# Two-layer graph kernel: first layer's neighbour sums in 512-column matmuls, with its row work re-staged

## The edit

The first layer's sums go into all 512 columns of the accumulator, the high part of z into the first 256 and the low part into the last, with one matmul for each block; VectorE adds the two halves. `turn` is split so that its second half stands between units 1 and 2 of the sums. ScalarE makes the floats of the last unit (`last_unit`), copies the words of a tile ahead of most of the bytes of the next, and writes the row's high part (`row_high`). The shift that was computed and added after the normalisation is folded into scale and bias (`norm_shift` on GpSimd, one operation in `row`), for which the four vectors of the dot products are adjusted once (`fold_vectors`). The row has two buffers, its low part and two of the dots are done one tile later, and the rows are stored at another place of the DMA queue. Each spilled chunk is stored in four pieces. Step 0 of block 0 stands ahead of the row of tile 30, and further late row work moves to later steps. In the ending the bias matmul is of two rows in fp32r, gates are formed two tiles at a time, and three residual additions move to GpSimd.

```diff
+MEAN = -16.0
 FOLD = -1.0 / 240.0
...
+TILE0 = 4
 AGGR0 = 3
...
                 sp.dma_start(x1_dram[rows_of(nt, t), :], x1p[:, i, :].bitcast(F32)).then_inc(s_x1out[i], 16)
 
-            def spill(k):
+            def spill(k, piece):
                 sp.wait_ge(s_word, 2 * TPB * (k + 1))
-                sp.dma_start(spill_dram[k], adjw[:, slot_of(k), :, :].rearrange("p a n -> p (a n)"))\
+                groups = slice(piece * NG // PIECES, (piece + 1) * NG // PIECES)
+                words = slice(piece * NG // PIECES * CHUNK, (piece + 1) * NG // PIECES * CHUNK)
+                sp.dma_start(spill_dram[k][:, words], adjw[:, slot_of(k), groups, :].rearrange("p a n -> p (a n)"))\
                     .then_inc(s_spill, 16)
 
             def stream(m, t):
                 if there(m):
                     raw_in(m, t)
-                if there(m - 5):
-                    tile_out(m - 5, (t - 5) % TPB)
+                if there(m - 4):
+                    tile_out(m - 4, (t - 4) % TPB)
                 if there(m - 1):
                     tile_in(m - 1, (t - 1) % 4)
                 for k in range(SPILL):
-                    if isinstance(m, int) and m == TPB * (k + 1) + 2:
-                        spill(k)
+                    for piece in range(PIECES):
+                        if isinstance(m, int) and m == TPB * (k + 1) + 2 + piece:
+                            spill(k, piece)
 
...
             xs_in(1, 1)
-            for m in range(NT + 1, NT + 3):
-                stream(m, m % TPB)
+            stream(NT + 1, 1)
             xs_in(2, 2)
+            stream(NT + 2, 2)
+            xs_in(3, 3)
+            xs_in(4, 4)
             stream(NT + 3, 3)
-            xs_in(3, 3)
-            stream(NT + 4, 0)
...
+            def norm_shift(m, i):
+
+                pool.wait_ge(s_c0, TILE0 * m + AGGR0)
+                past(pool)
+                pool.tensor_scalar(shift[:, i:i + 1], mv[:, i, 0:1], MEAN, u[:, i, ONES:ONES + 1], ALU.mult, ALU.add)\
+                    .then_inc(s_shift, 1)
+                norm_scale(i, s_c0, TILE0 * m + AGGR0, s_rstd0, m)
+                pool.wait_ge(s_shift, 2 * m + 1)
+                pool.wait_ge(s_rstd0, 2 * m + 2)
+                past(pool)
+                pool.tensor_scalar(shift[:, i:i + 1], shift[:, i:i + 1], rstd[:, i:i + 1], SHIFT, ALU.mult, ALU.mult)\
+                    .then_inc(s_shift, 1)
+
             def fix(m, i):
...
+                    norm_shift(m - 2, t % 2)
+                if there(m - 3):
+                    fix(m - 3, (t - 3) % 2)
                 if there(m):
                     degrees(m, t)
-                if there(m - 2):
-                    norm_scale(t % 2, s_c0, TILE0 * (m - 2) + AGGR0, s_rstd0, m - 2)
-                if there(m):
                     own_z(m, t)
-                if there(m - 2):
-                    fix(m - 2, t % 2)
...
                             norm_scale(t % 2, s_mv, p * TPB + t + 1, s_rstd1, p * TPB + t)
             last = (NB - 1) * TPB
-            pool.memset(ones4[:, :], 1.0).then_inc(s_one4, 1)
+            pool.wait_ge(s_em, NB * NT)
+            pool.memset(ones4[0:2, :], 1.0).then_inc(s_one4, 1)
+            pool.tensor_scalar(bias_hi[0:2, :], bgB[0:2, :], 1.0, 0.0, ALU.mult, ALU.add).then_inc(s_one4, 1)
+            pool.wait_ge(s_one4, 2)
+            pool.tensor_tensor(bias[0:2, :], bgB[0:2, :], bias_hi[0:2, :].bitcast(F32), ALU.subtract)\
+                .then_inc(s_one4, 1)
+            pool.tensor_scalar(onesr[0:2, :], ones4[0:2, :], 1.0, 0.0, ALU.mult, ALU.add).then_inc(s_one4, 1)
+            pool.wait_ge(s_one4, 4)
+            pool.tensor_scalar(bias[0:1, :], bias_hi[0:1, :].bitcast(F32), 1.0, 0.0, ALU.mult, ALU.add).then_inc(s_one4, 1)
...
-                pool.tensor_scalar(xe4[:, t, D:2 * D], xe4[:, t, D:2 * D], 0.5, None, ALU.add).then_inc(s_xl4, 1)
+                pool.tensor_tensor(xe4[:, t, 0:D], xe4[:, t, 0:D], xe4[:, t, D:2 * D], ALU.add).then_inc(s_xl4, 1)
                 pool.wait_ge(s_xl4, 2 + t)
-                pool.tensor_tensor(xe4[:, t, 0:D], xe4[:, t, 0:D], xe4[:, t, D:2 * D], ALU.add).then_inc(s_x4, 1)
-            for t in range(TPB):
+                pool.tensor_scalar(xe4[:, t, 0:D], xe4[:, t, 0:D], 2.0, 1.0, ALU.mult, ALU.add).then_inc(s_x4, 1)
+
+            def residual4(t):
+                pool.wait_ge(s_th4, t + 1)
+                pool.wait_ge(s_x4, t + 1)
+                pool.tensor_tensor(r4[:, t, :], w4[:, t, :], xe4[:, t, 0:D], ALU.add).then_inc(s_r4, 1)
+
+            def scale4(t):
                 pool.wait_ge(s_mv4, t + 1)
-                pool.tensor_tensor(vr4[:, t:t + 1], mv4[:, t, 1:2], consts[:, 2:3], ALU.add).then_inc(s_vr4, 1)
+                pool.tensor_tensor(vr4[:, t:t + 1], mv4[:, t, 1:2], consts[:, 5:6], ALU.add).then_inc(s_vr4, 1)
                 if t < TPB - 1:
...
@@ -668,6 +710,14 @@
                     pool.wait_ge(s_rs4, t + 1)
                     pool.tensor_tensor(nm4[:, t, 1:2], nm4[:, t, 0:1], rs4[:, t:t + 1], ALU.mult).then_inc(s_nm4, 1)
 
+            residual4(0)
+            residual4(1)
+            scale4(0)
+            residual4(2)
+            scale4(1)
+            scale4(2)
+            scale4(3)
+
...
+            def row_high(m, i):
+                act.wait_ge(s_c0, TILE0 * m + 4)
+                after(act, s_x1out[i], 8 * (m - i))
+                past(act)
+                act.copy(x1p[:, i, 0:D], u[:, i, :]).then_inc(s_x1h, 1)
...
-            def tile(m, t, prev):
+            def last_unit(m, slot, t):
+
+                act.wait_ge(s_word, 2 * m + 2)
+                after(act, s_mm, UNITS * m)
+                g, unit = JU // PACK, UNITS - 1
+                past(act)
+                act.activation(
+                    af0[:, unit, :].rearrange("p (g b i) -> p g b i", g=g, b=PACK),
+                    adjw[:, bass.ds(slot, 1), unit * g:(unit + 1) * g, t * P:(t + 1) * P].bitcast(U8)
+                    .rearrange("p a g (i b) -> p (a g) b i", b=PACK), ACT.Copy, bias=-ZERO).then_inc(s_af3, 1)
+
+            def tile(m, t, slot, before):
 
                 if there(m):
-                    to_bytes(m, t, 0)
-                    to_bytes(m, t, 1)
-                copy_words(m - 1, prev, (t - 1) % TPB, 0)
+                    copy_words(m, slot, t, 0)
+                if there(m + 1):
+                    to_bytes(m + 1, (t + 1) % TPB, 0)
+                    to_bytes(m + 1, (t + 1) % TPB, 1)
+                if there(m - 1):
+                    last_unit(m - 1, before, (t - 1) % TPB)
                 if there(m):
-                    to_bytes(m, t, 2)
-                    to_bytes(m, t, 3)
-                copy_words(m - 1, prev, (t - 1) % TPB, 1)
+                    copy_words(m, slot, t, 1)
+                if there(m + 1):
+                    to_bytes(m + 1, (t + 1) % TPB, 2)
+                if there(m - 2) and not (isinstance(m, int) and m == NT):
+                    row_high(m - 2, t % 2)
+                if there(m + 1):
+                    to_bytes(m + 1, (t + 1) % TPB, 3)
 
...
                     copy_words(0, slot_of(0), 0, q - 11)
+            act.wait_ge(s_prep, 9)
+            act.wait_ge(s_vb, 16 * 5)
+            for v in range(4):
+                after(act, s_vsum, v - 1)
+                act.activation(junk[:, v % 2, :], VB[:, v, :], ACT.Copy, accum_out=vfold[:, 0, v:v + 1])\
+                    .then_inc(s_vsum, 1)
             for s in range(SPILL + 1):
-                if s == SPILL:
...
             for k in range(NT):
                 step(k, slB0[:, :], 0, k, True)
+                if k == 1:
+                    row_high(NT - 2, 0)
+                if k == 10:
+                    row_high(NT - 1, 1)
                 if k == SL_STEP + 4:
...
 
-                c, ui, own, sums = m * TILE0, u[:, :], pre[:, t % 2, :], bank[t % 2]
+                c, ui, own, sums = m * TILE0, u[:, t % 2, :], pre[:, t % 2, :], bank[t % 2]
                 dve.wait_ge(s_mm, UNITS * m + UNITS)
                 dve.wait_ge(s_pre, m + 1)
-                after(dve, s_dots, m)
-                dve.scalar_tensor_tensor(out=ui, in0=sums[:, 0:D], scalar=rdeg[:, t, 0:1], in1=own,
-                                         op0=ALU.mult, op1=ALU.add).then_inc(s_pl, 2)
+                after(dve, s_dots, m - 1)
+                dve.scalar_tensor_tensor(out=ui, in0=sums[:, D:2 * D], scalar=rdeg[:, t, 0:1], in1=own,
+                                         op0=ALU.mult, op1=ALU.add).then_inc(s_pl, 1)
+                dve.wait_ge(s_pl, 2 * m + 1)
+                dve.scalar_tensor_tensor(out=ui, in0=sums[:, 0:D], scalar=rdeg[:, t, 0:1], in1=ui,
+                                         op0=ALU.mult, op1=ALU.add).then_inc(s_pl, 1)
                 dve.wait_ge(s_in[t], 4 * (m - t) + 16)
                 dve.wait_ge(s_pl, 2 * m + 2)
...
             def dot(m, t, v):
 
                 if v >= 2:
-                    dve.wait_ge(s_c0, m * TILE0 + 4 + v)
+                    dve.wait_ge(s_dot, 3 * m + v - 1)
```

(188 more changed lines are left out.)

33 lines of the change are left out of this document (12 added, 21 removed).

## The computation

```python
deg = jnp.maximum((adj != 0).astype(jnp.float32).sum(-1), 1.0)
# layer 0, x is 4096 x 256, adj 4096 x 4096 of zeros and ones
a_norm = dinv * (adj + eye) * dinv                      # dinv = rsqrt(deg)
h0 = relu((a_norm @ x + x) @ W + b)
x = layernorm(x + h0)
# layer 1
attn_a = sigmoid(concat([adj @ x, x]) @ Wa.T + ba);  attn_b likewise with Wb, bb
h = x @ W_sa
scores = (h @ a_left)[:, None] + (h @ a_right)[None, :]
e = where(adj != 0, exp(-leaky_relu(scores, 0.01)), 0)
x_a = e / (e.sum(1, keepdims=True) + 1e-5) @ h
x_b = adj @ (x @ W_gcnb) + b_gcnb
out = layernorm(x + sigmoid(attn_a * x_a + attn_b * x_b))
```

## The kernel as it stood

| | |
|---|---|
| time, median of 3 runs | 956.67 us (956.19 to 963.06) |
| profiled execution: its own time, span | 956.34 us, 954.5 us |
| mean granted TensorE clock in the profiled execution | 0.997 of full speed |
| TensorE busy | 944.2 us (99%) |
| VectorE, ScalarE, GpSimd busy | 691.5, 667.6, 571.0 us |
| first layer's sums on the chain (L1284) | 25% of the span |
| TensorE's idle time before L1395, first step of the second layer | 1.1 us, ended by ScalarE |
| DMA throughput, highest of 40 slices of 24 us | 375 GB/s |

### One profiled run, no edit

One profiled execution on the slowest core, in us unless ns is written; L12 is line 12 of the kernel. 1 busy time (PEld: TensorE's weight loads), 2 busy tenths in 40 slices (PEclk: granted clock), 3 DMA queues, 4 the chain that ended last, 5 costly groups with the idle time before them and its releaser, 6 DMA issues.

```text
span 954.5 us, 19791 instructions
## 1 busy us (share of the span) xinstructions
PE 944.2 (99%) x5554; PEld 838.7 (88%) x5554; DVE 691.5 (72%) x1387; ACT 667.6 (70%) x1233; POOL 571.0 (60%) x767
## 2 busy tenths in 40 slices
PE   9999999999999999999999999999999999999996
PEld 9999999999999788888888888888888888888885
DVE  5788888889888743577577667757757766875774
ACT  6876566666562787867867877777787786677773
POOL 0366667767775665565565555656565665665665
PEclk9999999999999999999999999999999999999998
DMA  9899998888884245434363433333343342434322
GB/s 319 242 314 375 365 330 285 288 288 300 295 285 141 67 160 186 189 139 154 117 231 112 140 123 115 143 108 142 113 146 118 108 161 99 154 104 148 121 93 72
DMA packets 54060, 176.42 MB, mean 185 GB/s; under 512 B 6370, under 2 KB 20482, under 8 KB 45186
## 3 DMA queue, kind: packets, MB, share of 16 engines
q1 hardware_dynamic: 54018, 175.94, 53.6%
HBM read 159.12 MB, written 16.79 MB: 184 GB/s over the span
## 4 chain that ended last, share of the span: by engine, by line
PE 97%; DVE 2%; ACT 0%; issue 0%; POOL 0%; POOLq 0%; DVEq 0%; ACTq 0%
PE bank L1284 25%; PE bank L1395 12%; PE bank L1399 12%; PE bank L1396 12%; PE bank L1380 12%; PE bank L1379 12%; PE bank L1413 4%; PE bank L1272 3%; PE bank L1326 2%; PE bank L1311 1%; PE bank L1258 0%; PE bank L1452 0%; DVE st L1224 0%; DVE w L1215 0%; PE bank L1429 0%
## 5 line engine op out<-in xcount | busy, mean ns | idle before, releaser
L612 POOL TENSOR_TENSOR elo<-em,ehi 128x512 fp32r<-128x512 f32 x256 | 338.6, 1323 | 249.4 <-ACT ehi L781 249.4
L1040 DVE SCALAR_TENSOR_TENSOR em<-bank,qsr,af 128x512 f32<-128x512 f32 x256 | 191.1, 749 | 180.6 <-ACT bank L772 175.8
L1284 PE MATMUL bank<-X,af 128*128 128x256 f32 x2048 | 253.1, 284 | 0.0
L1284 PEld LDWEIGHTS bank<-X,af 128*128 128x128 f32 x2048 | 247.4, 192 | 0.0
L768 ACT ACTIVATE af<-adjw 128x512 fp32r (+1 forms) x256 | 161.3, 630 | 100.3 <-PE bank L1380 89.6
L1395 PE MATMUL bank<-ehi,xs 128*128 128x512 f32 x512 | 199.5, 390 | 1.1 <-ACT ehi L781 1.1
L1379 PE MATMUL bank<-af,xs 128*128 128x512 f32 x512 | 199.8, 390 | 0.0
L1380 PE MATMUL bank<-af,xs 128*128 128x512 f32 x512 | 199.5, 390 | 0.0
L1396 PE MATMUL bank<-ehi,xs 128*128 128x512 f32 x512 | 199.4, 389 | 0.0
L772 ACT ACTIVATE bank<-slB,nsr 128x512 f32 (+1 forms) x256 | 173.1, 676 | 5.8 <-DVE em L1040 5.8
L781 ACT CAST ehi<-em 128x512 fp32r<-128x512 f32 x256 | 155.3, 607 | 6.7 <-DVE em L1040 6.7
(11 more groups left out here) (145 smaller groups left out, 1061.9 us busy)
## 6 DMA issues: line engine op xcount, KB each, us to landing
raw<-in_adj_dram SPq DMA_DIRECT2D x128, 512.0 KB, 5.5
xs<-x_parts SPq DMA_DIRECT2D x64, 1024.0 KB, 4.9
x_parts<-x1p SPq DMA_DIRECT2D x32, 256.0 KB, 5.6
xe<-x_parts SPq DMA_DIRECT2D x32, 256.0 KB, 3.9
xres<-in_x_dram SPq DMA_DIRECT2D x32, 128.0 KB, 5.4
adj_spill<-adjw SPq DMA_DIRECT2D x2, 2048.0 KB, 10.6
adjw<-adj_spill SPq DMA_DIRECT2D x2, 2048.0 KB, 9.3
X_in<-in_x_dram SPq DMA_DIRECT2D x7, 512.0 KB, 10.0
```

The costliest lines, as they stand in the source:

```text
L612: pool.tensor_tensor(elo[:, k % EH_SLOTS, :], em[:, k % EM_SLOTS, :], ehi[:, k % EH_SLOTS, :].bitcast(F32), ALU.subtract).then_inc(s_elo, 1)
L1040: dve.scalar_tensor_tensor(out=em[:, k % EM_SLOTS, :], in0=e1x[0 if first else k % 2][:, :], scalar=qsr[:, col:col + 1], in1=af[:, k % AF_ ...
L1284: ins = pe.matmul(bank[i][:, 0:D], af0[:, unit, j * P:(j + 1) * P], X[:, unit * JU + j, part * D:(part + 1) * D], start=(unit == 0 and j = ...
```

## Timing with the edit

Run time went up by 2.3%.

The changed kernel takes 981.93 us (median of 4 runs, 979.56 to 985.0); the kernel before, run again beside it, takes 956.97 us. The ratio is 1.023, with a 95% interval of 1.020 to 1.027: 2.3% slower, where 1.3% faster was forecast. The profiled execution took 981.72 us, with a span of 979.9 us.

A forecast was written before the change was run, and what follows sets the result against it. TensorE was taken to bound the first layer. From 956.7 us, 13 (wide sums), 1 (hand-over) and 2 (ending) came off and 4 (row store, vector adjustment) went on: about 944 us, range 938 to 953.

The forecast's parts named there:

- The wide sums: First layer, TensorE: 32 wide matmuls take 7.25 us in place of 64 narrow ones; 0.42 us less a tile, about 13 us.
- VectorE keeps up: First layer: VectorE drops a conversion, the shift and the high part for one addition; about 6.6 us of an 8.12 us tile.
- ScalarE keeps up, with little room for late data: First layer: ScalarE goes from 5.3 to 6.8 us a tile with added conversion and high part, which fits 8.12 us.
- The row store: First layer's DMA queue: the store, two tiles closer to its fix, may hold back the next quarters' loads; 3 us allowed.
- the strongest way to the other side: First layer: blocked row stores delay every tile's loads, period 8.8 us, about 964 us; slower by over 1% given 0.07.
- Bandwidth: First layer's DMA queues: 306 GB/s at the shorter period fits, but with the spill they would need about 375 GB/s.
- Adjusting the four vectors: First layer, ahead of tile 1: adjusting the four vectors costs 1 us.
- Hand-over and ending: Second layer: the 1.1 us wait for its first step goes; shorter bias matmuls and moved residuals save 2 us in the ending.

## Review

### Why the prediction was wrong

The forecast was 944 us, and the kernel took 981.9 us. The main cause: the change moved the store of the finished rows one tile up in the DMA queue and the row's last step (GpSimd's fix) one tile down, so that the queue waits about 5 us in each tile for the fix, with the next tile's adjacency loads behind it. The queue's wait for the fix was 144.9 us in the first layer, and ScalarE's wait for the loads 59.2 us. With the store alone put one tile later the kernel took 949.5 us in place of 981.9 us, and a tile of the first layer 8.45 us on average in place of 9.33 us.

**The wide sums.** The prediction took 0.42 us off a tile, from the 0.226 us that a 512-column matmul adds in the second layer. The step was right in kind and too large: an undisturbed tile of the changed kernel takes 8.25 us, where the kernel before took 8.54 us, so 0.29 us, or 9 us over the layer in place of 13. With wide sums alone and the eight transposes in one piece the tile took 8.15 us; the other 0.1 us goes with the split of the transposes, the only other change to what TensorE does there. Forty-eight wide sums in a row took 11.02 us, 0.230 us each. The Trainium skill, in "TensorE: Matmul & The Clock Gate", section "Wait — 56ns, not 53.3ns?", has 215.7 ns from start to start for 512 columns at the full clock; the 230 ns of this kernel's fp32r sums are measured, and they decide.

**VectorE keeps up.** This held. With the loads in time VectorE was busy 41.0 of 50 us, 6.8 us of a tile of 8.24 us, where the prediction had 6.6 us. What it did not see is how much hung on this: the kernel before with wide sums alone, and the one addition that they need, took 977.7 us, with a tile of 9.08 us set by VectorE, 0.71 us of it a new wait for GpSimd. The gain of the width exists only together with the work taken off VectorE.

**ScalarE keeps up, with little room for late data.** Both halves were right. With the loads in time it was busy 39.2 of 50 us, 6.5 us a tile where the prediction had 6.8 us, and TensorE reached its own pace. With late loads it became the carrier: the last unit's floats stand in its order behind two quarters of bytes, so TensorE waited 24.0 us for them. With that unit back on VectorE, and the store still too early, ScalarE waited even longer for data (84.0 us) and the kernel took 963.3 us. With the unit on VectorE and the store one tile later it took 953.3 us. So the store costs 32.5 us with the unit on ScalarE (981.9 less 949.5) and 10.0 us with it on VectorE (963.3 less 953.3): some 22 us of the loss need both.

**The row store.** This is the step that failed. The prediction saw that the store stands closer to its fix and "may hold the next quarters' loads back by a few us", and put 3 us on it for the whole kernel, the spill's bandwidth included. The delay was a few us indeed, but in every tile, about 5 us. It closes a loop: loads wait for the store, the store for the fix, the fix stands in the order of VectorE and GpSimd behind work that needs the sums, and the sums need the loads. Round that loop the trace of the changed kernel has 18.6 us for two tiles, 9.3 us a tile, above TensorE's 8.25 us, and the loop is the period. Against an undisturbed layer (31 x 8.25 + 7.35 = 263.1 us) the changed kernel took 296.4 us: 33 us lost, 11 times what was allowed. The prediction named this very mechanism as the strongest way to the other side, but with a period of 8.8 us and 964 us, and gave slower by over 1% a chance of 0.07. No sum stands behind that period, nor behind the 3 us; the sum round the loop (landing of a load, two quarters of bytes, the unit, the sums, the additions, the row's steps, the fix) is what was left out.

Two experiments bound this cause from both sides. With the store left where the change put it, and only the fix made earlier on VectorE and GpSimd, the kernel took 959.5 us. With only the store moved up, by two places, in the kernel before, so that the loop closes within one tile, it took 1189.5 us; one turn was 17.6 us from fix to fix. The first of the two leaves 10 us against the later store: the queue still waited 90.5 us for the fix.

**Bandwidth.** The fear was that the two spilled chunks would fill the queues (375 GB/s). In the changed kernel bandwidth was not what was short (301 GB/s and a DMA share of 0.85 between 70 and 110 us). With the store one tile later the share is 0.99 between 110 and 150 us, and TensorE is busy 36.2 of 40 us. Those 3.8 us of idle time come near the 3 us of the prediction, but by another way. Full queues alone do not cost them: with the store as changed and the fix made earlier the same 40 us have a share of 1.00 and 350 GB/s, and TensorE is busy 39.9 us; with the store later and the unit on VectorE it is busy 39.4 us at 1.01 and 341 GB/s. What ScalarE waits for with the store one tile later is, between 105 and 155 us, 1.7 us of data and 12.5 us before the high part of a row, where by the code the last store out of that buffer must have landed; in the longest case it was issued 8.0 us before. So a store that stands late has a price too, as it frees its buffer late.

**Adjusting the four vectors.** The 1 us allowed for it does not show: in the changed kernel TensorE's tiles follow each other without a stall from the start of the first layer at 39.6 us to 70 us.

**Hand-over and ending.** The first wait for the second layer's step did not go (1.1 us before, 0.98 us after, with 0.57 us at the next step), and the second layer's steps took 2.3 us more. Of these 2.0 us lie in the first five steps: from the first matmul of the layer to the last pair of the fifth step it was 12.8 us in the kernel before and is 14.8 us in the changed kernel. The ending gained 1.5 us of the 2 us forecast. A bias matmul adds 0.31 us in place of 0.62 us; the prediction took a row of 0.62 us for two bias matmuls of 0.3 us, where it is one, in two pieces.

### What to carry to other kernels

In an in-order DMA queue a store is also a wait. When a store moves, or the step that it waits for, write down the loop from that wait through the loads behind it back to the step, add its durations, and divide by the number of tiles that it spans: if this exceeds the period of the bottleneck engine, it is the new period, however much slack each engine has. A relief of the bottleneck (here the wide sums) is worth its full price only after the next engine has been relieved by as much.

### What the runs showed of the hardware

**The clock fell in two stalls.** In the changed kernel TensorE stood still for 3.1 us up to 152.66 us. Windows of one or two us (busy of each engine, then clock, DMA share, GB/s):

```profile
150.00:152.00 2.00, 0.00 (x0) 0.00 (x0) 0.27 (x2) 1.49 (x3) 1.55 (x4) 0.88 0.99 390
152.00:153.00 1.00, 0.34 (x1) 0.34 (x2) 0.00 (x0) 1.00 (x3) 0.64 (x3) 0.50 1.05 329
...
157.00:158.00 1.00, 1.00 (x5) 0.81 (x4) 0.93 (x3) 0.67 (x2) 0.00 (x0) 0.50 0.98 389
...
159.00:160.00 1.00, 1.00 (x7) 0.80 (x6) 0.17 (x1) 1.00 (x3) 0.84 (x3) 1.00 0.39 156
```

The granted clock is 0.50, the level of 1.2 GHz, from 152 to 158 us, and 1.00, 2.4 GHz, from 159 us. Eight sums and the start of the transposes behind them are 3.57 us apart there (152.66 to 156.23 us), against 1.96 us at the full clock (72.26 to 74.22 us). So this stall of 3.1 us cost more than itself. The one other fall in the layer came with the stall of 3.1 us up to 131.42 us; behind the stall of 2.9 us up to 91.92 us the clock was 1.00. The Trainium skill, in "TensorE: Matmul & The Clock Gate", section "What's actually happening", has these two levels, 1.2 and 2.4 GHz, and the trace agrees. In the kernel before with the store moved up, where TensorE stalled in every tile, the mean granted clock of the whole execution was 0.918.

**One operation, two durations, by what GpSimd does beside it.** The low part of a row on VectorE, 128 x 256, took 947 ns (median) in the kernel before, as a scalar_tensor_tensor, and 418 ns in the changed kernel, as a plain tensor_tensor. The form is not the reason. First the kernel before, then the changed kernel with the store one tile later:

```profile
123.76 0.47 DVE L975 SCALAR_TENSOR_TENSOR x1p<-u,row_sb,x1p 128x256 fp32r<-128x256 f32 x1
...
208.41 0.99 POOL L578 TENSOR_TENSOR pre<-pre,b0B 128x256 f32<-128x256 f32 x1
208.73 0.95 DVE L975 SCALAR_TENSOR_TENSOR x1p<-u,row_sb,x1p 128x256 fp32r<-128x256 f32 x1
```

```profile
179.78 1.05 POOL L593 TENSOR_TENSOR pre<-pre,b0B 128x256 f32<-128x256 f32 x1
180.16 0.95 DVE L1065 TENSOR_TENSOR x1p<-u,x1p 128x256 fp32r<-128x256 f32 x1
```

In the kernel before, three of the 32 low parts had nothing of GpSimd beside them and took 0.47 to 0.48 us; 28 stood beside the last 0.67 us of GpSimd's addition of 256 columns (L578) and took 0.94 or 0.95 us, and one, which met less of it, took 0.61 us. The tensor_tensor takes 0.95 us too where it meets the same addition. In the changed kernel 29 of the first 31 low parts met operations of one column only, and took 0.41 or 0.42 us; the other two met wide ones and took 0.80 and 1.48 us. So VectorE's room in the changed kernel comes in part from when GpSimd does its addition, and moving work on one of the two engines can change the time of the other.
